# Summing gated task matrices: part of the sum moves to TensorE as products with diagonal matrices, and GpSimd leaves the stage

**Profile.** The page is one execution under the profiler, slowest core; times in us unless marked ns, Lnnn a source line. Parts: engine busy times, 40 slices in busy tenths (PEclk is TensorE's granted clock), DMA queues, the critical chain, the costliest instruction groups (busy, mean ns, idle before and its releaser), DMA issues.

```text
span 956.6 us, 11303 instructions; the slowest of 8 cores (946.0 to 956.6 us)
## 1 busy us (share of the span) xinstructions
PE 804.2 (84%) x3902; PEld 413.1 (43%) x3930; DVE 583.9 (61%) x1714; ACT 301.8 (32%) x528; POOL 344.3 (36%) x250
## 2 busy tenths in 40 slices
PE   6889776666878999889999988868879989999862
PEld 3456345555657434344433433334323344344431
DVE  1776689999996573753342456378768433532367
ACT  2343521111110011012343452364435654233323
POOL 0002578888897571841000500200000014434113
PEclk9999979988989999999999999989889989999776
DMA  8101400000000500003000040142040000000200
GB/s 258 30 1 45 149 1 1 1 2 1 1 1 1 189 1 0 1 1 114 1 0 1 20 87 1 25 78 48 1 150 2 1 1 1 0 1 0 88 0 6
DMA packets 16484, 31.34 MB, mean 33 GB/s; under 512 B 4911, under 2 KB 13344, under 8 KB 15008
## 3 DMA queue, kind: packets, MB, share of 16 engines
q1 hardware_dynamic: 15660, 30.52, 11.2%
q0 software_dynamic: 768, 0.10, 0.1%
HBM read 28.71 MB, written 1.70 MB: 32 GB/s over the span
## 4 chain that ended last, share of the span: by engine, by line
PE 55%; DVE 26%; issue 7%; POOL 4%; ACT 4%; DMA 2%; SPq 0%; POOLq 0%; DVEq 0%; ACTq 0%
PE banks L1438 6%; PE banks L1453 5%; DVE work L883 5%; PE banks L2232 4%; DVE late_weights L2073 3%; PE banks L2233 3%; PE banks L2276 3%; DVE work L921 3%; PE banks L1874 3%; PE banks L1852 3%; PE banks L1833 2%; DVE work L914 2%; PE banks L1088 1%; PE banks L629 1%; PE banks L1318 1%
## 5 line engine op out<-in xcount | busy, mean ns | idle before, releaser
L987 POOL TENSOR_TENSOR work<-work 128x1024 f32<-128x1024 f32 x64 | 141.7, 2245 | 7.5 <-ACT work L808 6.4
L2073 DVE TENSOR_REDUCE late_weights<-banks 128x1 f32<-128x512 f32 (+3 forms) x192 | 95.4, 549 | 25.3 <-PE banks L1835 13.7
L1899 ACT ACTIVATE work<-banks 128x1024 f32<-128x1024 f32 (+3 forms) x96 | 73.9, 811 | 77.9 <-PE banks L1854 54.2
L883 DVE SCALAR_TENSOR_TENSOR work<-banks,work 128x1024 f32<-128x1024 f32 x64 | 76.8, 1211 | 14.4 <-PE banks L694 14.0
L2197 POOL DMA_DIRECT2D work<-late_weights x24 | 12.7, 534 | 192.7 <-DVE late_weights L2070 139.1
L236 POOL TENSOR_TENSOR rstd<-variance_eps,constants 128x4 f32<-128x4 f32 (+1 forms) x17 | 17.0, 998 | 175.5 <-DVE variance_eps L220 175.3
L694 PE MATMUL banks<-work 128*128 128x512 bf16 x112 | 37.8, 411 | 49.0 <-DVE work L883 45.9
L629 PE MATMUL banks<-constants,work 128*128 128x128 f32 x512 | 73.9, 293 | 4.1 <-DVE expert_weights L897 4.0
L1438 PE MATMUL banks<-xT,expert_weights 128*128 128x512 f32 x136 | 74.1, 628 | 2.6 <-ACT work L1504 2.6
L1504 ACT ACTIVATE work<-banks,expert_weights 128x512 f32<-128x512 f32 x68 | 46.2, 686 | 94.7 <-PE banks L1438 94.6
L629 PEld LDWEIGHTS banks<-constants,work 128*128 128x128 f32 x512 | 65.4, 153 | 20.5 <-issue 11.4
(11 more groups left out here) (332 smaller groups left out, 1545.2 us busy)
## 6 DMA issues: line engine op xcount, KB each, us to landing
expert_weights<-in_e_w SPq DMA_DIRECT2D x2, 2176.0 KB
late_weights<-in_t_tw SPq DMA_DIRECT2D x1, 2048.0 KB, 9.2
work<-split_q SPq DMA_DIRECT2D x32, 64.0 KB
expert_weights<-in_t_tw SPq DMA_DIRECT2D x1, 2048.0 KB, 7.5
work<-split_k SPq DMA_DIRECT2D x8, 192.0 KB
expert_weights<-in_e_wg SPq DMA_DIRECT2D x1, 1152.0 KB, 7.2
expert_weights<-in_e_wu SPq DMA_DIRECT2D x1, 1152.0 KB, 10.0
expert_weights<-in_e_wd SPq DMA_DIRECT2D x1, 1152.0 KB, 12.0
```

The lines of the kernel that those rows point to most:

```text
L883: dve.scalar_tensor_tensor(out=weights, in0=net.pairs[(2, 0)[h % 2]][:, :], scalar=8.0, in1=weights, op0=ALU.is_gt, op1=ALU.mult).then_inc ...
L987: pool.tensor_tensor(out=e, in0=bc(fx[:, h, :], 2, PKEYS), in1=bc(ed[:, PH + h, :], 1, PKEYS), op=ALU.mult).then_inc(net["p_pairs"], 1)
L1899: act.activation(self.e[:, n % 2, 2 * pair:2 * pair + 2, lo:GW], net.pairs[2 + pair][:, :].rearrange("p (q t) -> p q t", q=2)[:, :, lo:GW] ...
L2073: dve.reduce_max(self.m[:, r, 2 * it + half, h:h + 1], bank[:, 0:width], AX.X).then_inc(net["f_unit_read"], 1)
```

**Timings so far.**

| | before |
|---|---|
| median of 3 runs | 958.24 us (957.34 to 959.45) |
| profiled execution's own time | 958.45 us |
| its span on the slowest core (core 4) | 956.6 us |
| busy share: PE, DVE, POOL, ACT | 84%, 61%, 36%, 32% |
| gates known (end of L2669 on DVE) | 934.74 us into the span |
| first product with m1 (L2618) starts | 944.49 us |
| first product with m2 (L2624) starts | 948.82 us |
| store is issued (L2777) | 954.51 us |

**Reference program.**

```python
h = relu(einsum('bsh,oh->bso', x, gate_w1) + gate_b1)
g = (einsum('bso,eo->bse', h, gate_w2) + gate_b2).mean(axis=1)   # b x 8 gates
mW1 = W1 + einsum('be,efh->bfh', g, TW1)     # 8 matrices of 512 x 128
mb1 = b1 + g @ Tb1
mW2 = W2 + einsum('be,ehf->bhf', g, TW2)     # 8 matrices of 128 x 512
mb2 = b2 + g @ Tb2
u = gelu(einsum('bsh,bfh->bsf', x, mW1) + mb1[:, None, :])
out = einsum('bsf,bhf->bsh', u, mW2) + mb2[:, None, :]
```

**Modification.** TensorE takes the first 3 tasks of m1 and the first 4 of m2: ScalarE writes a diagonal matrix per gate (the identity scaled by the gate, 128 x 128), and a product of that with the task matrix, added up in a PSUM bank, is the sum. The first two tasks of m2 come ahead of the products with m1 in TensorE's order, the other two behind them. VectorE does the remaining 5 and 4 tasks on 512 columns at a time, each linked to the one before, and then adds the PSUM bank in two halves. GpSimd's additions are gone; it does only the norm.

```diff
-    HELPED = (3, 4)
+    SHARES, SOONER = (3, 4), 2
...
-        self.scaled = a.take(2, max(self.HELPED), GW)
+        self.diag = a.take(max(self.SHARES), P)
...
         pe.matmul(bank[0][:, 0:8], self.hrep, self.gw2, start=True, stop=True).then_inc(net["t_gate"], 1)
+        self.share_pe(pe, 0, range(self.SHARES[0]))
+        self.share_pe(pe, 1, range(self.SOONER))
         for c in range(C3):
             if c % 2 == 0:
                 pe.wait_ge(net["t_merged"], 1 + c // 2)
             pe.matmul(bank[4 + c][:, 0:OUT_W], self.m1[:, c * P:(c + 1) * P], self.xq, start=True, stop=True) \
               .then_inc(net["t_up"], 1)
+        self.share_pe(pe, 1, range(self.SOONER, self.SHARES[1]))
...
+    def share_pe(self, pe, m, tasks):
+
+        net = self.net
+        for e in tasks:
+            pe.wait_ge(net["t_diag"], e + 1)
+            last = e == self.SHARES[m] - 1
+            mm = pe.matmul(net.bank[1 + m], self.diag[:, e, :], (self.tw1, self.tw2)[m][:, e, :], start=(e == 0), stop=last)
+        if last:
+            mm.then_inc(net["t_shared"], 1)
...
         act.wait_ge(net["t_gates"], 1)
-        for m, tw in enumerate((self.tw1, self.tw2)):
-            for i in range(self.HELPED[m]):
-                e = E3 - self.HELPED[m] + i
-                act.activation(self.scaled[:, m, i, :], tw[:, e, :], ACT.Copy, scale=self.g[:, e:e + 1]) \
-                   .then_inc(net["t_scaled"], 1)
+        for e in range(max(self.SHARES)):
+            act.activation(self.diag[:, e, :], net.ident, ACT.Copy, scale=self.g[:, e:e + 1]).then_inc(net["t_diag"], 1)
...
-            for e in range(E3 - self.HELPED[i]):
-                for h in halves:
-                    ch.link(dve.scalar_tensor_tensor(out=m[:, h], in0=tw[:, e, h], scalar=g[:, e:e + 1],
-                                                     in1=(m if e else w)[:, h], op0=ALU.mult, op1=ALU.add), 1)
+            for e in range(self.SHARES[i], E3):
+                ch.link(dve.scalar_tensor_tensor(out=m, in0=tw[:, e, :], scalar=g[:, e:e + 1],
+                                                 in1=w if e == self.SHARES[i] else m, op0=ALU.mult, op1=ALU.add))
             ch.link(dve.tensor_tensor(out=tmp, in0=tb, in1=g if i else bc(g, 1, C3), op=ALU.mult))
-            dve.wait_ge(net["t_helped"], i + 1)
+            dve.wait_ge(net["t_shared"], i + 1)
             for h in halves:
-                dve.tensor_tensor(out=m[:, h], in0=m[:, h], in1=self.scaled[:, i, 0, h], op=ALU.add) \
+                dve.tensor_tensor(out=m[:, h], in0=m[:, h], in1=net.bank[1 + i][:, h], op=ALU.add) \
                    .then_inc(net["t_merged"], 1)
...
-        for m in range(2):
-            for i in range(1, self.HELPED[m]):
-                first = self.scaled[:, m, 0, :]
-                pool.wait_ge(net["t_scaled"], sum(self.HELPED[:m]) + i + 1)
-                ins = pool.tensor_tensor(out=first, in0=first, in1=self.scaled[:, m, i, :], op=ALU.add)
-                if i + 1 < self.HELPED[m]:
-                    ch.link(ins)
-            ins.then_inc(net["t_helped"], 1)
         net.norm_pool(pool, LN[7])
```

**Estimate beforehand.** VectorE bounds the stage before, TensorE after; the first half of m2 is merged at 946.4 against L2624's start at 948.82, 2.4 us sooner. 958.24 - 2.4 is 955.8, with small waits 956.0 us, range 954.3 to 957.8.

**After the run.** New time over old: 0.9957, so close to no change.

The changed kernel takes 954.26 us (median of 5 runs, 953.63 to 955.5). Beside runs of the kernel before on the same chips the ratio is 0.9957, with a 95% interval of 0.9942 to 0.9971: faster by 0.43%, about 4.1 us of 958.24 (2.8 to 5.6). One of the five runs of the kernel before in that comparison was disturbed and is left out of the ratio.

What follows compares the result with a forecast made beforehand.

Steps and rivals of the forecast that it cites:

- Contention between the two, which the change removes: VectorE's ten half-width operations on m1 take 0.91 us each while GpSimd adds in SBUF, 0.41 once it is idle.
- The path then moves to TensorE: After VectorE's m1 tasks shrink to about 4.1 us, TensorE's diagonal products bound the stage; m1 is merged at 940.4, 4 us sooner.
- VectorE's part of m1: VectorE's five full-width tasks of m1, at no more than twice 0.41 us each, need about 4.1 us, to 938.9 instead of 943.8.
- The price of a product: One diagonal product of 512 columns on TensorE was estimated at 1.9 us at half clock and 1.0 at full clock.
- Behind it nothing changes: After L2624, whose start moves 2.4 us sooner from 948.82, the rest of the path was to stay as before.
- The two products for m2 ahead give half of that back: Two m2 products on TensorE ahead of L2618 give back half of the 4 us by which m1 is merged sooner.
- The clock staying at half throughout, with 963.9 us: Slower case: TensorE's products run at half clock to 952.3, L2624 takes 1.8 us more; slower by over 0.2% had chance 0.09.

**Why the prediction was right in its mechanism and short in its size.**

The measured 954.26 us lies at the low edge of the predicted 954.3 to 957.8 us, 0.04 us outside it; the forecast of a faster kernel was right, and the gain was 4.1 us (2.8 to 5.6) instead of 2.2. One step was wrong in kind: that nothing changes behind the start of the products with m2.

**Main cause.** GpSimd no longer adds while VectorE works on m1. In the kernel before VectorE's ten half-width operations took 9.10 us beside GpSimd; with GpSimd's additions left out and all else kept they took 4.05 us, and the stretch from gates to store (from the end of VectorE's gates operation to the issue of the store) fell by 5.06 us at full clock, from 19.77 to 14.71. With the change the five full-width operations take 3.90 us; with GpSimd's additions put back beside the change they took 6.21, and the stretch grew from 16.39 to 17.87 us. Full width alone, beside GpSimd, was worth 0.1 to 0.4 us.

**The sum.** TensorE has to do the summing in GpSimd's place, and that costs 1.7 us of the 5.06 (16.39 us, against 14.71 where GpSimd's additions are left out and nobody does them). TensorE's steady work keeps its clock up, and that gives 0.9 us as a mean over the cores. 5.06 - 1.7 + 0.9 is 4.3 us, with 4.1 us measured. The mean stands here for the slowest core, whose time is the metric; that is an estimate.

**"Contention between the two, which the change removes": right.** It rested on 0.91 against 0.41 us for the same operation with and without GpSimd at work. The 0.91 is a mean of two kinds: five of the ten operations start 0.40 us apart, and the five that run beside GpSimd's five additions 1.41 us apart; five times 1.01 us is the difference between 9.10 and 4.05. VectorE's part of m1 was forecast at 4.1 us and took 3.90. The Trainium skill (SBUF — State Buffer, section Who interferes with whom) says that a VectorE instruction with two inputs in SBUF contends with a GpSimd instruction that reads SBUF. The Trainium skill says too (SBUF — State Buffer, section Summary: rules for kernel authors) that the one that comes second waits until the first has finished. The runs agree for VectorE: each of the five ended 0.28 us behind the end of a GpSimd addition that had started ahead of it (rows in the last section), and in the kernel before with full-width operations one on 128x32 took 1.13 us beside GpSimd's additions where it takes 0.18 alone.

**"The path then moves to TensorE": right.** VectorE waits 0.92 and 0.89 us for TensorE's sums.

**The price of a product: too high.** A product of a diagonal with a task matrix was estimated at 1.9 us at half and 1.0 at full clock, from the span of a row of four narrower products. Such a span is longer than the time after which the next row can start: on core 4 after the change four products shown as 1.89 us from 939.82 end at 941.71, and the next row starts at 941.55. From start to start that trace has 0.86 us for a product at full clock: 938.11 to 939.82 is two of them. In the forecast the two products for m2, the four with m1 and the last two for m2 took 6.0 us; between the two merges' starts it was 5.16 (938.38 to 943.54). With a first merge 0.2 us sooner than forecast as well, the products with m2 start 10.72 us behind the gates, against 11.66 forecast: this is 0.9 us of the miss.

**"Behind it nothing changes": this step failed.** It was read from core 4, where the products with m2 already ran at full clock before (2.00 us). On four other cores they ran at half clock, 3.78 us: TensorE had been idle for 10 us, the products with m1 ran at half clock on all eight cores, and the clock rose 14.0 to 14.1 us behind the gates on four cores, just as the products with m2 began, and 18.3 to 18.5 us on the others, behind their end. With the change TensorE's gaps are 0.7 us and less, and these products take 2.00 us on all eight. With TensorE kept at work by thirteen products that nobody reads, and VectorE as slow as before, the stretch was 19.79 to 19.81 us on all eight cores, where it had been 19.77 on four and 21.55 on four: 1.78 us on half the cores, 0.9 us as the mean. By this mean it is the other part of the miss; the times alone, with a gain of 2.8 to 5.6 us, can't resolve it. The Trainium skill (TensorE: Matmul & The Clock Gate, Part 1) says that the clock stands at 1.2 GHz when TensorE has been idle and at 2.4 GHz when it has been busy. The windows of core 0 agree: 0.54 in the idle spell and 0.50 behind it in the kernel before, 1.00 where TensorE was kept at work.

**"The two products for m2 ahead give half of that back": the time was counted, the reading was wrong.** TensorE has to do these two products at some point, and in this place they cost nothing more. With all four m2 tasks behind the products with m1 those start 1 us sooner, but TensorE idles while VectorE merges m1 and the stretch is 0.85 us longer (17.24 us as the mean). The two fill a gap.

**The clock staying at half throughout, with 963.9 us: did not come.** On core 4 the clock was 0.50 from 933.7 to 937.0 us and 1.00 from 937.2 on, and the products with m2 took 2.00 us on every core.

**What to carry to other kernels.**

A helper engine can cost more than it brings: compare the same operation of the helped engine with and without the helper at work before counting on the help, and if the two differ as here (0.91 against 0.41 us), look for a place for the helper's share that does not read SBUF through GpSimd. When TensorE takes that share, its time is not wholly lost, because steady work keeps its clock up for the products behind. Read a stretch on all cores before sizing it: here core 4, from which the forecast was read, was one of those that had less to gain (3.4 and not 5.2 us).

**What was not expected of the hardware.**

VectorE loses one wait for each GpSimd addition, and the width of its operation hardly matters. These are two of the five pairs on core 4 in the kernel before (start, duration; one operation each):

```profile
936.18 1.39 POOL L2697 TENSOR_TENSOR work<-work 128x512 f32<-128x512 f32 x1 [8.48 <-ACT work L2641]
936.36 1.49 DVE L2678 SCALAR_TENSOR_TENSOR work<-late_weights,work 128x256 f32<-128x256 f32 x1
...
937.65 1.33 POOL L2697 TENSOR_TENSOR work<-work 128x512 f32<-128x512 f32 x1
937.77 1.49 DVE L2678 SCALAR_TENSOR_TENSOR work<-late_weights,work 128x256 f32<-128x256 f32 x1
```

GpSimd's addition ends at 937.57 and the VectorE operation at 937.85, 0.28 us later; the next pair ends at 938.98 and 939.26. So a half-width operation loses 1.01 us beside an addition. In the kernel before with full-width operations, beside the same five additions, a full-width one loses 0.89 us (start to start 1.67 to 1.69 us, against 0.79), and the small one of 128x32 loses 0.95. There three wide operations, the small one and the first half of the merge each meet one addition: five again. That is why full width alone gained so little; what counts is the number of GpSimd's additions.

GpSimd loses less. Its additions took 1.32 to 1.44 us beside the half-width operations and up to 1.71 beside the full-width ones, against 1.27 us for the same shape in another layer (L2359).

An operation with one operand in PSUM does not pay: with GpSimd's additions put back beside the change the merge from PSUM took 0.75 us while GpSimd was adding; in the kernel before with full-width operations the merge from SBUF took 1.87. So a helper's sum that lies in PSUM can be merged while GpSimd works.

The granted clock rose at different moments of the same stretch on the eight cores, so that the kernel before had two lengths for it, 1.78 us apart, in one execution. What sets the moment on a core no run here shows.
